# Self-attention step of a fused perceiver layer: normalising and transposing the next pair's rows one step earlier, and moving the gate's transpose behind the projections

## The chip, the cores and the metric

One core of one Trainium2 chip runs the whole kernel. The metric is the device time of that core in microseconds (us), as the median of several executions. The trace comes from one further, profiled execution. In it TensorE is PE (its weight loads are PEld), VectorE is DVE, ScalarE is ACT, GpSimd is POOL and SyncE is SP. Each engine works through its own queue of instructions in order, and the queues meet only at semaphores.

## What is computed

The input is 16 sequences of 64 rows and 256 features, with a context of 256 rows for each sequence. Three blocks follow one another: cross attention to the context, self attention with 16 heads of 16 features and a causal mask, and a feed-forward block of 8 experts, of which each picks its 256 best rows by a gate. The middle one is what the change touches, with the gate behind it:

```python
x = x + _L0_attn_ref(_layernorm(x), W_qkv, b_qkv, W_out, b_out)      # self attention
x = x + _L0_ffn_ref(_layernorm(x), Wg, W1, b1, W2, b2)               # gated experts

def _L0_attn_ref(x, W_qkv, b_qkv, W_out, b_out):
    qkv = (x @ W_qkv + b_qkv).reshape(b, s, h, 3 * hd)
    q, k, v = qkv[..., :hd], qkv[..., hd:2 * hd], qkv[..., 2 * hd:]
    logits = einsum('bshd,bkhd->bhsk', q, k) / sqrt(hd)
    logits = where(k_pos > q_pos, -inf, logits)
    out = einsum('bhsk,bkhd->bshd', softmax(logits), v).reshape(b, s, d)
    return out @ W_out + b_out

# gate of the experts: S = sigmoid(xt @ Wg).T, the CAP best rows of each expert
```

## The kernel before

Two sequences of 64 rows make one pair of 128 rows, one per partition, so there are NT = 8 pairs. The cross attention runs over the pairs, then the self attention runs over them, then the gate's search and the experts. The self attention is a pipeline with one step per pair. Step n computes the scores, the softmax and the values of pair n; it also prepares pair n+1 (normalised rows z1, transposed to z1T, projected to q, k and v), finishes pair n-1 (output projection, residual x3, its statistics), prepares the residual x2 and the statistics of pair n+2, and handles the gate of pair n-2 (normalised rows hh, transposed to hT, gate logits LG). `schedule` writes steps 0 and 1 out, runs steps 2 to 5 as a loop of two steps per turn, and writes steps 6 and 7 out. Step 7 prepares no further pair and has its own order, `attn_end`.

What sets the order inside a step is the order in which the code of each engine is written, in one `attn_step` per engine (lines 698, 1125, 1441 and 1708 for PE, DVE, ACT and POOL). Nothing reorders it afterwards. The names in it:

- PE: `attn_scores` (the causal mask at L597, then 16 small matmuls of q against the block-diagonal keys bdk at L603), `z1_transpose` (L612), `qk_project` (L621), `v_project` (L628), `prob_transpose_attn` (L682), `ao_transpose` (L638), `ao_project` (L644), `attn_values` (L674), `h_transpose` (L651), `gate_logits` (L665).
- DVE: `attn_max` (row maximum L1056 and its subtraction L1057, for each half of the heads), `z_attn` (z1, L1048), `z_ffn` (hh, L1106), `residual` (x2 and its statistics, L1039 to L1044), `block_keys` (L1065), `attn_evac_v` (L1076), `keep_logits` (copies LG away, L1110), `attn_residual` (x3 and its statistics, L1094 to L1100), `attn_norm` (L1085, L1086).
- ACT: `evac_z1T` (L1410), `evac_hT` (L1435), `evac_aoT` (L1427), `attn_exp` (L1423), `evac_sq` (L1415, L1417), `evac_aprobT` (L1439), `h_high` (L1431).
- POOL: `block_keys_low` (L1689), `link_pow` (a reciprocal square root on one column, L1697), `bias_residual` (L1700), `h_low` (L1705).

The accumulators are eight PSUM banks. S[0] and S[1] hold scores; R[0] holds z1's transpose, then v; R[1] holds q and k, and the transpose of hh; bank 6 holds both the output of the values (AO) and the gate's logits (LG); X (bank 7) holds the transpose and the projection of ao, in its first 256 columns only. Because AO and LG are in one bank, PE waits before `attn_values` of pair n until DVE has copied the logits of pair n-2 away:

```python
if second:
    pe.wait_ge(lg_set, n - 1 + 1)
attn_values(n, u, range(0, 8)).then_inc(apv_mm, 1)
```

`second` is true from step 2 on. `lg_set` starts at 1, so the wait of step n is met by `keep_logits(n - 2)` of the same step.

Of the kernel before, what the change touches and what calls it, by code (L numbers as in the profile page):

```python
# [10 lines left out]
P = 128  # L11
B, SQ, D = 16, 64, 256
SK = 256
PAIRS = B // 2
DK = D // P
# [6 lines left out]
NT = PAIRS  # L22
# [20 lines left out]
def build(nc, t, h_dram, out):  # L43
    ctx = ExitStack()
    with ctx:
# [21 lines left out]
        ident = sb("ident", [P, P])  # L67
# [95 lines left out]
        hh = [sb(f"hh{u}", [P, D]) for u in range(2)]  # L163
# [104 lines left out]
        AO = bank[6][:, 0:AH * (AD + 1)].rearrange("p (h e) -> p h e", h=AH)  # L268
        LG = bank[6][:, 3 * P:4 * P]
        X = bank[7]  # L270

        passed, half_set, idle_set = sem("passed"), sem("half_set"), sem("idle_set")
        block = ctx.enter_context(nc.Block())
# [127 lines left out]
        def _(pe):  # L401
# [188 lines left out]
            def attn_scores(n):  # L590

                pe.wait_ge(sqT_set, n + 1)
                pe.wait_ge(bdk_set, n + 1)
                at_least(pe, amax_step, 4 * n)
                pe.wait_ge(bdk_low_set, n + 1)
                for r in range(2):
                    mm(S[r][:, :], rep_id[:, :], causal[:, :, :], start=True, stop=False)  # L597

                for g in range(2):
                    for b in range(2):  # L600
                        for r in range(2):
                            rows = slice(64 * r, 64 * r + 64)
                            last = mm(S[r][64 * b:64 * b + 64, 4 * SQ * g:4 * SQ * (g + 1)],  # L603
                                      sqT[rows, g, 64 * b:64 * b + 64], bdk[rows, g, b, :, :], start=False, stop=(g == 1))
                            if g == 1 and b == 1:
                                last.then_inc(as_mm, 1)

            def z1_transpose(m):
                pe.wait_ge(z1_set, m + 1)
                at_least(pe, av_set, m)  # L610
                for c in range(DK):
                    last = tr(R[0][:, c * P:(c + 1) * P], z1[:, c * P:(c + 1) * P], ident[:, :])  # L612
                last.then_inc(z1T_mm, 1)

            def qk_project(m):

                pe.wait_ge(z1T_set, m + 1)
                for w in range(2):
                    for g in range(2):
                        for c in range(DK):  # L620
                            last = mm(R[1][:, (2 * w + g) * P:(2 * w + g + 1) * P], sw[:, w, c, g * P:(g + 1) * P],  # L621
                                      z1T[:, c, :], start=(c == 0), stop=(c == DK - 1))
                last.then_inc(qk_mm, 1)
# [7 lines left out]
            def ao_transpose(n):  # L631
                pe.wait_ge(ao_step, 2 * n + 2)
                if isinstance(n, int) and n == 0:
                    pe.wait_ge(wo_set, NT + 1)
                else:
                    pe.wait_ge(x3_step, 4 * n - 3)
                for c in range(DK):
                    last = tr(X[:, c * P:(c + 1) * P], ao[:, c * P:(c + 1) * P], ident[:, :])  # L638
                last.then_inc(aoT_mm, 1)
# [6 lines left out]

            def h_transpose(n, u):
                pe.wait_ge(h_set, n + 1)
                pe.wait_ge(bdk_set, min(n + 3, NT) if isinstance(n, int) else n + 3)
                for c in range(DK):  # L650
                    last = tr(R[1][:, c * P:(c + 1) * P], hh[u][:, c * P:(c + 1) * P], ident[:, :])  # L651
                last.then_inc(hT_mm, 1)

            def gate_logits(n, norms):
# [43 lines left out]
            def attn_step(n, u, load, proj, post, ahead, second):  # L698
                if not proj:
                    attn_end(n, u)  # L700
                    return
                attn_scores(n)
                if second:
                    h_transpose(n - 2, u)
                if proj:
                    z1_transpose(n + 1)
                if post:
                    ao_transpose(n - 1)
                if proj:
                    qk_project(n + 1)  # L710
                if second:
                    gate_logits(n - 2, n)
                prob_transpose_attn(n, 0)
                if proj:
                    v_project(n + 1)
                prob_transpose_attn(n, 1)
                if post:
                    ao_project(n - 1)
                pe.wait_ge(av_set, n + 1)
                at_least(pe, ao_step, 2 * n)  # L720
# [3 lines that stand above are left out]
# [159 lines left out]
        def _(dve):  # L883
# [239 lines left out]
                link(v.memset(base[0][:, :], 0), shift_step, 3)  # L1123

            def attn_step(n, u, load, proj, post, ahead, second):
                if second and proj:
                    z_ffn(n - 2, u, load - 2 - u)
                if proj and post:
                    z_attn(n + 1)
                attn_max(n, 0)  # L1130
                attn_max(n, 1)
                if not proj:
                    z_ffn(n - 2, u, load - 2 - u)
                if ahead:
                    residual(n + 2)
                if second and proj:
                    keep_logits(n - 2)
                if proj:
                    block_keys(n + 1)
                    attn_evac_v(n + 1, 1 - u)  # L1140
                if post:
                    attn_residual(n - 1, 1 - u, load - 2)
                attn_norm(n)
# [165 lines left out]
        def _(act):  # L1309
# [122 lines left out]

            def evac_hT(n):
                act.wait_ge(hT_mm, n + 1)
                a.copy(hT[:, :, :], R[1][:, 0:D].rearrange("p (c n) -> p c n", c=DK)).then_inc(hT_set, 1)  # L1435

            def evac_aprobT(n, g):
                act.wait_ge(apT_mm, 2 * n + g + 1)
                a.copy(aprobT[:, 4 * g:4 * g + 4, :], PT[g][:, :].rearrange("p (k n) -> p k n", k=4)).then_inc(apT_set, 1)  # L1439

            def attn_step(n, u, load, proj, post, ahead, second):
                if second and proj:
                    evac_hT(n - 2)
                if proj:
                    evac_z1T(n + 1)
                if post and proj:
                    evac_aoT(n - 1)
                attn_exp(n, 0)
                if not proj:
                    evac_aoT(n - 1)  # L1450
                attn_exp(n, 1)
                if proj:
                    evac_sq(n + 1)
                evac_aprobT(n, 0)
                evac_aprobT(n, 1)
                if second:
                    h_high(n - 2, u)
# [100 lines left out]
        def _(pool):  # L1558
# [147 lines left out]
                                h_h[:, bass.ds(n, 1), :].bitcast(FP32), ALU.subtract).then_inc(hl_set, 1)  # L1706

            def attn_step(n, u, load, proj, post, ahead, second):
                if proj:
                    block_keys_low(n + 1)  # L1710
                if ahead:
                    link_pow(a_rstd, a_veps, a_step, 4 * n + 12, ar_set)
                    bias_residual(n + 2)
                if post:
                    link_pow(f_rstd, f_veps, x3_step, 4 * n, fr_set)
                if second:
                    h_low(n - 2, u)
# [124 lines left out]
```

## Time and profile before

| what | value |
|---|---|
| median of 3 executions | 355.62 us (355.0 to 355.88) |
| the profiled execution: its time | 354.45 us |
| the profiled execution: its span, first to last instruction | 352.6 us |
| granted TensorE clock over the span | 0.989 of full speed |
| PE busy / DVE busy / ACT busy / POOL busy, of the span | 89% / 75% / 63% / 49% |
| self attention, steps 0 to 7 (mask of step 0 to mask of step 7) | 135.93 to 202.97 us of the span |

A time in a row is counted from the start of the span. A row of the timeline names the engine, the source line and the operation, what it writes and reads, and in brackets how long the engine stood idle before it and what it was waiting for. Busy time of PE overlaps from one matmul to the next, so the distance between two starts is the surer measure of what an item costs its engine.

### The profile page before, as it was taken

To read this page: it belongs to the slowest core of one execution; us is meant where nothing else is said; L and a number is where in the kernel's file an instruction comes from. 1 tells how busy PE (TensorE), PEld (TensorE's weight loads), DVE (VectorE), ACT (ScalarE), POOL (GpSimd) and SP (SyncE) were. 2 spreads that over 40 slices of the span, in tenths; PEclk is the share of its full clock that TensorE was granted. 3 is DMA by queue.
4 is the path that set the end of the run, shared out by engine and by line. 5 is a ranking of instruction groups with operands and counts; after the bars stand their busy time and mean duration, and the time that the engine had idled before them with its cause. 6 is when DMAs were issued, how large, how long until landed. Compare 5 with 4: busy or idle time off the path is not lost.

```text
span 352.6 us, 8709 instructions
## 1 busy us (share of the span) xinstructions
PE 314.4 (89%) x2990; PEld 264.8 (75%) x3001; DVE 264.4 (75%) x736; ACT 223.4 (63%) x447; POOL 173.0 (49%) x214
## 2 busy tenths in 40 slices
PE   8899899999999978889898967569998999999991
PEld 4588788888878856667677745128998999999991
DVE  3598877878768886789899875977688788766730
ACT  2467668576587667474544664402598988999770
POOL 2667856427254163334433324641456866685423
PEclk9999999999999999999999998999999999999997
DMA  6925425144162003920000011003628866966122
GB/s 206 366 59 148 64 92 149 7 146 96 53 156 37 22 0 127 337 76 17 31 30 15 31 46 45 1 2 85 216 39 275 233 194 211 302 167 176 17 30 30
DMA packets 28175, 38.22 MB, mean 108 GB/s; under 512 B 5168, under 2 KB 21680, under 8 KB 28144
## 3 DMA queue, kind: packets, MB, share of 16 engines
q1 hardware_dynamic: 25168, 33.88, 31.3%
q0 software_dynamic: 2976, 3.93, 6.1%
q8 instruction: 18, 0.29, 0.4%
q14 instruction: 13, 0.11, 0.1%
HBM read 33.60 MB, written 4.21 MB: 107 GB/s over the span
## 4 chain that ended last, share of the span: by engine, by line
PE 47%; DVE 16%; issue 13%; ACT 11%; DMA 5%; POOL 5%; POOLq 1%; SPq 0%; ACTq 0%; DVEq 0%
ACT hid_h L1542 4%; ACT bank L1543 4%; PE bank L845 3%; PE bank L482 3%; PE bank L493 3%; DMA shared<-rstd_dram 3%; PE bank L846 3%; PE bank L847 3%; PE bank L505 3%; DVE over L1160 3%; PE bank L459 2%; PE bank L830 2%; PE bank L832 2%; PE bank L831 2%; PE bank L418 2%
## 5 line engine op out<-in xcount | busy, mean ns | idle before, releaser
L1751 POOL DMA_INDIRECT out<-y,tok_out x16 | 29.8, 1863 | 34.0 <-ACT y L1513 31.8
L845 PE MATMUL bank<-w_h,hid_h 128*128 128x256 f32 x128 | 37.4, 292 | 2.2 <-DVE hid_l L1237 2.2
L1237 DVE TENSOR_TENSOR hid_l<-bank,hid_h 128x512 fp32r<-128x512 f32 x32 | 22.1, 692 | 21.8 <-ACT bank L1543 21.7
L1542 ACT ACTIVATE hid_h<-bank,b 128x256 fp32r<-128x256 f32 x64 | 33.0, 515 | 6.0 <-PE bank L832 5.7
L1319 ACT ACTIVATE arena<-arena,nmx 128x256 f32<-128x256 f32 x64 | 29.1, 502 | 11.8 <-DVE nmx L954 11.7
L830 PE MATMUL bank<-exT_h,w_h 128*128 128x256 f32 x128 | 36.3, 283 | 0.0
L846 PE MATMUL bank<-w_l,hid_h 128*128 128x256 f32 x128 | 35.7, 279 | 0.0
L847 PE MATMUL bank<-w_h,hid_l 128*128 128x256 f32 x128 | 35.6, 279 | 0.0
L831 PE MATMUL bank<-exT_l,w_h 128*128 128x256 f32 x128 | 35.6, 278 | 0.0
L832 PE MATMUL bank<-exT_h,w_l 128*128 128x256 f32 x128 | 35.6, 278 | 0.0
L1543 ACT ACTIVATE bank<-bank,b 128x256 f32<-128x256 f32 x64 | 31.6, 494 | 0.0
L1689 POOL TENSOR_TENSOR arena<-skT,head_rows 128x256 f32<-128x256 f32 x16 | 11.3, 729 | 32.7 <-ACT sqT L1417 32.7
L845 PEld LDWEIGHTS bank<-w_h,hid_h 128*128 128x128 f32 x128 | 24.0, 188 | 4.1 <-DVE hid_l L1237 3.9
L952 DVE TENSOR_SCALAR arena<-bank 128x512 f32<-128x512 f32 x32 | 21.9, 684 | 4.6 <-PE bank L482 4.2
L1573 POOL TENSOR_TENSOR c_rstd<-c_veps,minus_half 128x4 f32<-128x4 f32 x8 | 8.2, 1030 | 33.7 <-DVE c_veps L906 33.6
L1758 POOL TENSOR_TENSOR w_l<-shared,w_h 128x512 fp32r<-128x512 f32 x18 | 23.4, 1356 | 2.3 <-DVE thr L1186 1.6
L830 PEld LDWEIGHTS bank<-exT_h,w_h 128*128 128x128 f32 x128 | 24.2, 189 | 0.4 <-DVE exT_l L1295 0.4
L831 PEld LDWEIGHTS bank<-exT_l,w_h 128*128 128x128 f32 x128 | 24.1, 188 | 0.0
L846 PEld LDWEIGHTS bank<-w_l,hid_h 128*128 128x128 f32 x128 | 24.1, 188 | 0.0
L832 PEld LDWEIGHTS bank<-exT_h,w_l 128*128 128x128 f32 x128 | 24.0, 188 | 0.0
L847 PEld LDWEIGHTS bank<-w_h,hid_l 128*128 128x128 f32 x128 | 24.0, 188 | 0.0
L954 DVE TENSOR_REDUCE nmx<-arena 128x2 f32<-128x512 f32 x32 | 22.0, 686 | 1.1
(252 smaller groups left out, 969.7 us busy)
## 6 DMA issues: line engine op xcount, KB each, us to landing
shared<-in_w SPq DMA_DIRECT2D x16, 1024.0 KB, 9.0
shared<-in_ctxT SPq DMA_DIRECT2D x8, 512.0 KB, 7.1
shared<-in_ctx SPq DMA_DIRECT2D x8, 512.0 KB, 6.2
shared<-rstd_dram SPq DMA_DIRECT2D x7, 256.0 KB, 5.3
b<-in_b SPq DMA_DIRECT2D x8, 128.0 KB, 3.8
out<-x SPq DMA_DIRECT2D x8, 128.0 KB, 1.7
h_dram<-hh SPq DMA_DIRECT2D x8, 128.0 KB, 1.7
arena<-in_x SPq DMA_DIRECT2D x1, 640.0 KB, 8.8
```

Of the source, the lines that this page charges most:

```text
L830: mm(to, w1_h[u][:, c, cols], exT_h[:, c, :], start=(c == 0), stop=False)
L831: mm(to, w1_h[u][:, c, cols], exT_l[:, c, :], start=False, stop=False)
L832: last = mm(to, w1_l[u][:, c, cols], exT_h[:, c, :], start=False, stop=(c == DK - 1))
L845: mm(to, hid_h[:, f, cols], w2_h[u][:, f, :], start=(f == 0), stop=False)
L846: mm(to, hid_h[:, f, cols], w2_l[u][:, f, :], start=False, stop=False)
L847: last = mm(to, hid_l[:, f, cols], w2_h[u][:, f, :], start=False, stop=(f == FC - 1))
L1237: v.tensor_tensor(hid_l[:, fs, :], bank[k][:, :].rearrange("p (f n) -> p f n", f=2), hid_h[:, fs, :].bitcast(FP32), ALU.subtract).then_inc ...
L1319: last = a.activation(prob[:, h, :], prob[:, h, :], ACT.Exp, bias=nmx[:, h:h + 1])
L1542: a.activation(hid_h[:, f, :], features, ACT.Gelu, bias=bias)
L1543: last = a.activation(features, features, ACT.Gelu, bias=bias)
L1751: g.indirect_dma_start(out[:, :], bass.IndirectOffsetOnAxis(ap=tok_out[u][q][:, :], axis=0), y[u][q][:, :], None, compute_op=ALU.add).then ...
L1758: last = g.tensor_tensor(w1_l[u][:, :, cols], w1[u][:, :, cols], w1_h[u][:, :, cols].bitcast(FP32), ALU.subtract)
```

## The change

Nothing is computed differently; instructions move within the step, and one PSUM region changes.

- PE: `z1_transpose(n+1)` moves from behind the scores to the head of the step. `qk_project(n+1)` follows the scores directly. `h_transpose(n-2)` moves behind it, `v_project(n+1)` moves ahead of `ao_transpose(n-1)` and `gate_logits(n-2)`.
- `h_transpose` writes the second half of X in place of R[1] (for the last three pairs still R[1]), and no longer waits for `bdk_set`. `ao_transpose` writes the same bank and so gets a wait for `hT_set`, that is for ACT's copy of hT.
- DVE: `z_attn` for pair n+2 stands in step n behind the residual, the keys and values, in place of z_attn(n+1) at the head of step n. `z_ffn(n-2)` moves from ahead of `attn_max(n, 0)` to behind it. `attn_evac_v` and `block_keys` change places, and `keep_logits` moves behind both.
- ACT: `evac_hT` moves from the head of the step to behind the two exponentials, `evac_aoT` behind `evac_sq`.
- POOL: `link_pow` for a_rstd moves ahead of `block_keys_low`.

```diff
+        def h_half(n):
+            return R[1] if isinstance(n, int) and n >= NT - 3 else X[:, D:2 * D]
...
                     pe.wait_ge(x3_step, 4 * n - 3)
+                    if not isinstance(n, int) or n < NT - 2:
+                        pe.wait_ge(hT_set, n + 1)
...
                 pe.wait_ge(h_set, n + 1)
-                pe.wait_ge(bdk_set, min(n + 3, NT) if isinstance(n, int) else n + 3)
+                to = h_half(n)
...
+                z1_transpose(n + 1)
                 attn_scores(n)
+                qk_project(n + 1)
                 if second:
                     h_transpose(n - 2, u)
-                if proj:
-                    z1_transpose(n + 1)
+                prob_transpose_attn(n, 0)
+                v_project(n + 1)
                 if post:
                     ao_transpose(n - 1)
-                if proj:
-                    qk_project(n + 1)
                 if second:
                     gate_logits(n - 2, n)
-                prob_transpose_attn(n, 0)
-                if proj:
-                    v_project(n + 1)
                 prob_transpose_attn(n, 1)
...
             def attn_step(n, u, load, proj, post, ahead, second):
+                attn_max(n, 0)
                 if second and proj:
                     z_ffn(n - 2, u, load - 2 - u)
-                if proj and post:
-                    z_attn(n + 1)
-                attn_max(n, 0)
                 attn_max(n, 1)
...
                 if ahead:
                     residual(n + 2)
+                if proj:
+                    attn_evac_v(n + 1, 1 - u)
+                    block_keys(n + 1)
                 if second and proj:
                     keep_logits(n - 2)
-                if proj:
-                    block_keys(n + 1)
-                    attn_evac_v(n + 1, 1 - u)
+                if ahead:
+                    z_attn(n + 2)
                 if post:
                     attn_residual(n - 1, 1 - u, load - 2)
```

In the loop's second step PE's queue ran like this before (bank is any accumulator, z and probs are the rows and the softmax, arena with sqT the keys against the queries):

```order
L597 MATMUL bank<-causal,rep_id 128x512 x2
L603 MATMUL bank<-arena,sqT 64x256 x8
L651 MATMUL bank<-ident,hh 128x128 x2
L612 MATMUL bank<-ident,z 128x128 x2
L638 MATMUL bank<-ident,ao 128x128 x2
L621 MATMUL bank<-z1T,sw 128x128 x8
L665 MATMUL bank<-hT,wg_rep 128x128 x2
L682 MATMUL bank<-ident,probs 128x128 x4
L628 MATMUL bank<-sw,z1T 128x256 x2
L682 MATMUL bank<-ident,probs 128x128 x4
L644 MATMUL bank<-swo,aoT 128x256 x2
L674 MATMUL bank<-vbd,probs 64x34 x16
```

The same step of PE in the changed kernel (its lines stand 5 to 8 higher):

```order
L617 MATMUL bank<-ident,z 128x128 x2
L602 MATMUL bank<-causal,rep_id 128x512 x2
L608 MATMUL bank<-arena,sqT 64x256 x8
L626 MATMUL bank<-z1T,sw 128x128 x8
L659 MATMUL bank<-ident,hh 128x128 x2
L690 MATMUL bank<-ident,probs 128x128 x4
L633 MATMUL bank<-sw,z1T 128x256 x2
L646 MATMUL bank<-ident,ao 128x128 x2
L673 MATMUL bank<-hT,wg_rep 128x128 x2
L690 MATMUL bank<-ident,probs 128x128 x4
L652 MATMUL bank<-swo,aoT 128x256 x2
L682 MATMUL bank<-vbd,probs 64x34 x16
```

The transpose of z now stands between the previous step's values and this step's mask; the transposes of hh and ao have moved behind q and k, and behind v.

On DVE, in the loop's first step, the stretch from the statistics of x2 to the residual x3 ran like this before:

```order
L1043 TENSOR_SCALAR a_negmean<-a_mv 128x1
L1044 TENSOR_SCALAR a_veps<-a_mv 128x1
L1110 ISA
L1110 COPY gate_row<-bank 128x128
L1065 SCALAR_TENSOR_TENSOR arena<-bank,bqk,head_rows 128x256 x2
L1076 TENSOR_TENSOR vbd<-bank,bv 64x8x16 x4
L56 ISA
L1094 ISA
L1094 TENSOR_TENSOR x_0<-bank,arena 128x256
```

The same stretch of DVE in the changed kernel:

```order
L1048 TENSOR_SCALAR a_negmean<-a_mv 128x1
L1049 TENSOR_SCALAR a_veps<-a_mv 128x1
L1081 TENSOR_TENSOR vbd<-bank,bv 64x8x16 x4
L1070 SCALAR_TENSOR_TENSOR arena<-bank,bqk,head_rows 128x256 x2
L1115 ISA
L1115 COPY gate_row<-bank 128x128
L1053 TENSOR_SCALAR z<-arena,a_negmean,a_rstd 128x256
L56 ISA
L1099 ISA
L1099 TENSOR_TENSOR x_0<-bank,arena 128x256
```

The copy of the gate's logits now stands behind the values' and the keys' copies, and z has come in behind it.

## Rows read from the trace of the kernel before

**Rows 1.** Busy time by stretch (PE, PEld, DVE, ACT, POOL, clock, DMA): loop, end.

```profile
180.00:190.00 10.00, 9.02 (x97) 7.23 (x97) 9.09 (x27) 4.85 (x14) 3.86 (x6) 1.00 0.08 26
...
212.00:214.00 2.00, 2.00 (x7) 1.64 (x8) 0.21 (x1) 0.05 (x1) 0.00 (x0) 0.51 0.18 66
```

**Rows 2.** Timeline of DVE: start, us, line, operation, [idle before]; from steps 2, 5, 6.

```profile
156.59 0.41 DVE L1106 TENSOR_SCALAR hh<-x,f_negmean,f_rstd 128x256 f32<-128x256 f32 x1 [0.24 <-POOL f_rstd L1697]
...
157.24 0.69 DVE L1056 TENSOR_REDUCE amx<-bank 128x8 f32<-128x512 f32 x1
...
182.87 0.42 DVE L1094 TENSOR_TENSOR x<-bank,arena 128x256 f32<-128x256 f32 x1
...
184.25 0.25 DVE L1085 RECIPROCAL asum<-bank 128x16 f32<-128x16 f32 x1
...
184.99 0.81 DVE L1106 TENSOR_SCALAR hh<-x,f_negmean,f_rstd 128x256 f32<-128x256 f32 x1
185.72 0.40 DVE L1048 TENSOR_SCALAR z<-arena,a_negmean,a_rstd 128x256 f32 x1
186.04 0.68 DVE L1056 TENSOR_REDUCE amx<-bank 128x8 f32<-128x512 f32 x1
...
188.69 0.41 DVE L1039 TENSOR_TENSOR arena<-arena  x1
...
190.18 0.29 DVE L1110 COPY gate_row<-bank 128x128 f32 x1
190.38 0.87 DVE L1065 SCALAR_TENSOR_TENSOR arena<-bank,bqk,head_rows 128x256 f32<-128x256 f32 x2
191.16 1.19 DVE L1076 TENSOR_TENSOR vbd<-bank,bv 64x128 f32<-64x128 f32 x4
192.44 0.42 DVE L1094 TENSOR_TENSOR x<-bank,arena 128x256 f32<-128x256 f32 x1
...
195.62 0.68 DVE L1056 TENSOR_REDUCE amx<-bank 128x8 f32<-128x512 f32 x1
```

**Rows 3.** Timeline of PE in step 5, to the mask of step 6.

```profile
185.85 0.44 PE L651 MATMUL bank<-ident,hh 128*128 128x128 f32 x2 [0.58 <-DVE hh L1106]
186.18 0.44 PE L612 MATMUL bank<-ident,z 128*128 128x128 f32 x2
186.45 0.38 PE L638 MATMUL bank<-ident,ao 128*128 128x128 f32 x2
187.08 2.05 PE L621 MATMUL bank<-z1T,sw 128*128 128x128 f32 x16 [0.24 <-ACT z1T L1410]
...
192.11 1.13 PE L674 MATMUL bank<-vbd,probs 128*64 128x34 f32 x32
193.40 0.38 PE L597 MATMUL bank<-causal,rep_id 128*128 128x512 bf16 x1 [0.16 <-issue]
```

**Rows 4.** The chain that ended last, in step 0: values behind their wait.

```profile
143.30 0.14 issue
143.44 0.57 PE bank L674 x13
```

**Rows 5.** Timeline of PE, the item behind those values of step 0.

```profile
144.50 0.44 PE L466 MATMUL bank<-ident,on 128*128 128x128 f32 x2
```

**Rows 6.** Timeline of PE, the mask of step 7.

```profile
202.97 0.38 PE L597 MATMUL bank<-causal,rep_id 128*128 128x512 bf16 x1 [0.16 <-issue]
```

**Rows 7.** Timeline of DVE, the first maximum of step 7.

```profile
204.43 0.69 DVE L1056 TENSOR_REDUCE amx<-bank 128x8 f32<-128x512 f32 x1 [0.51 <-PE bank L603]
```

**Rows 8.** Timeline of ACT in step 5, the second exponential.

```profile
188.81 0.63 ACT L1423 ACTIVATE probs<-probs 128x512 f32<-128x512 f32 x1 [0.69 <-DVE probs L1057]
```

**Rows 9.** Timeline of POOL in step 5.

```profile
184.93 0.72 POOL L1705 TENSOR_TENSOR hid_l<-hh,hid_h 128x256 f32 x1
190.29 1.41 POOL L1689 TENSOR_TENSOR arena<-skT,head_rows 128x256 f32<-128x256 f32 x2 [4.64 <-ACT sqT L1417]
...
192.18 0.73 POOL L1700 TENSOR_TENSOR arena<-arena,bo 128x256 f32 x1
```

More of the change, by code:

```diff
@@ L648, in h_transpose @@
                 pe.wait_ge(h_set, n + 1)
-                pe.wait_ge(bdk_set, min(n + 3, NT) if isinstance(n, int) else n + 3)
+                to = h_half(n)
                 for c in range(DK):
-                    last = tr(R[1][:, c * P:(c + 1) * P], hh[u][:, c * P:(c + 1) * P], ident[:, :])
+                    last = tr(to[:, c * P:(c + 1) * P], hh[u][:, c * P:(c + 1) * P], ident[:, :])
                 last.then_inc(hT_mm, 1)
@@ L1434, in evac_hT @@
                 act.wait_ge(hT_mm, n + 1)
-                a.copy(hT[:, :, :], R[1][:, 0:D].rearrange("p (c n) -> p c n", c=DK)).then_inc(hT_set, 1)
+                a.copy(hT[:, :, :], h_half(n)[:, 0:D].rearrange("p (c n) -> p c n", c=DK)).then_inc(hT_set, 1)
             def evac_aprobT(n, g):
@@ L1441, in attn_step @@
             def attn_step(n, u, load, proj, post, ahead, second):
-                if second and proj:
-                    evac_hT(n - 2)
                 if proj:
                     evac_z1T(n + 1)
-                if post and proj:
-                    evac_aoT(n - 1)
                 attn_exp(n, 0)
@@ L1451, in attn_step @@
                 attn_exp(n, 1)
+                if second and proj:
+                    evac_hT(n - 2)
                 if proj:
                     evac_sq(n + 1)
+                if post and proj:
+                    evac_aoT(n - 1)
                 evac_aprobT(n, 0)
@@ L1708, in attn_step @@
             def attn_step(n, u, load, proj, post, ahead, second):
+                if ahead:
+                    link_pow(a_rstd, a_veps, a_step, 4 * n + 12, ar_set)
                 if proj:
@@ L1711, in attn_step @@
                 if ahead:
-                    link_pow(a_rstd, a_veps, a_step, 4 * n + 12, ar_set)
                     bias_residual(n + 2)
```

## The prediction

> **What bounds the kernel now.** I read the busy time by stretch first, then the timelines of DVE and PE over one step, and last the single waits in them. In a stretch of 10 us in the loop DVE is busy 9.09 us and PE 9.02 us [rows 1]; neither leaves much room, so the question is which of them waits for the other. DVE's timeline in step 5 shows hardly a gap: residual x3, its statistics, the normalisation of ao, hh, z, the two maxima, x2, the logits' copy, keys, values, and the next x3 begins 9.57 us after the last (182.87 to 192.44) [rows 2]. Its only stall is at hh. PE's timeline does show gaps: 0.58 us ahead of the transpose of hh, released by DVE, and 0.24 us ahead of the q and k projection, released by ACT [rows 3]. So in the loop DVE sets the pace and PE waits for DVE. From the first maximum of step 2 (157.24) to that of step 6 (195.62) four steps take 38.38 us, 9.60 each [rows 2]. From step 6 to step 7 it is 8.81 us (195.62 to 204.43) [rows 2, 7], without x2 and with DVE waiting 0.51 us for PE's scores [rows 7]: there PE sets the pace.
>
> **What is removed.** PE's two waits, 0.58 + 0.24 = 0.82 us a step, go: z is ready a step early, and hh is transposed behind 2 us of projections. PE is not the engine that sets the pace in steps 2 to 5, so this is worth nothing by itself there. On DVE the saving is at hh: it takes 0.73 us to the start of z (184.99 to 185.72), and ended when POOL's h_low had ended (184.93 + 0.72 = 185.65) [rows 2, 9]; z, without a POOL instruction beside it, takes 0.32 us to the next start (185.72 to 186.04) and hh with POOL idle 0.41 us in all [rows 2]. Behind the first maximum hh comes 1.3 us later, when h_low is over, so DVE saves 0.73 - 0.32 = 0.41 us a step. DVE's own list then needs some 9.2 us.
>
> **What is added.** The wait that was harmless and becomes late is that of the values for the copy of the logits. Before, the copy stood ahead of keys and values' copies and ended at 190.18 + 0.29 = 190.47, while PE came to its values at 192.11 [rows 2, 3]: 1.64 us of slack. Now 0.78 us of keys and 1.22 us of values' copies and 0.32 us of hh stand ahead of it. Behind the waiting values PE has the transpose of z, the mask and the scores, and for those DVE waits at the next step's first maximum. That closes a ring from maximum to maximum, which I add up:
>
> On DVE, from the first maximum to the end of the copied logits: two maxima and two subtractions 2.65 us (186.04 to 188.69), hh between them 0.32, x2 and its statistics 1.49 (188.69 to 190.18), the values' copy 1.22 (its 1.19 and 0.03 to the next start), keys 0.78 (190.38 to 191.16), the logits' copy 0.29 [rows 2]. Sum 6.75 us.
>
> On PE, from there to the next first maximum: release to the first matmul of the values 0.14 us, as where the values waited in step 0 [rows 4]; values to mask 1.29 (192.11 to 193.40), the transpose of z that now lies between them 0.27 (186.18 to 186.45) [rows 3]; mask to maximum 1.46, as in step 7 where DVE did wait for it (202.97 to 204.43) [rows 6, 7]. Sum 3.16 us.
>
> The ring is 6.75 + 3.16 = 9.91 us, over the 9.60 of now by 0.31. It is run through four times between steps 2 and 6: 4 x 0.31 = 1.24 us. The other engines stay beside it. DVE's list of 9.2 us leaves it waiting some 0.7 us a step. POOL's keys and residual come a bit later, but have 1.7 us (their end at about 191.70 against the mask at 193.40 [rows 3, 9]), and ACT's copies have PE's wait to hide in.
>
> Bounds of the PE part. Nearest from below: the values cost 1.06 us to the next item in step 0 (143.44 to 144.50) [rows 4, 5], and a release can cost 0.05 us rather than 0.14 as from the end of hh (185.80) to its transpose (185.85) [rows 2, 3]; that makes 2.84 us, a ring of 9.59, and a change of 0. From above: the full 0.44 us of the transpose [rows 3] in place of 0.27, and 0.1 us more for its own waits; that makes 3.43, a ring of 10.18, and 4 x 0.58 = 2.3 us. I take 1.29, since those values were issued in the same steps, with the same waits behind them.
>
> The new wait of `ao_transpose` for hT: ACT copies hT behind the second exponential, which starts 2.77 us behind the first maximum (186.04 to 188.81) and lasts 0.63 [rows 2, 8]; with hh in the way that is 3.7 us, and 4.1 with the copy. PE would come to `ao_transpose` about 3.5 us behind the maximum (what it has ahead of it is 1.9 us of q and k and three items of 0.3 to 0.9). It waits some 0.6 us, inside the time that it has to wait for the logits in steps 2 to 5: nothing. In step 6, where there is no x2 and no z left, the ring is 9.91 - 1.49 - 0.27 = 8.15 us, under the 8.81 of now, and PE's own list decides again: its hh wait is gone, this one has come. I take +0.1 us there, between -0.3 and +0.3.
>
> Ahead of step 2: the first maximum of step 1 comes 0.27 us later by the transpose ahead of it, but DVE has no hh and z ahead of its first maximum in step 2; against each other some -0.1 to +0.1, taken as 0. Step 7 and all that follows keep their order, so the shift reaches the end whole. Sum: 1.24 + 0.1 = about +1.3 us, from 354.45 to about 355.8 for a profiled execution. The median of the runs is 1.17 us above the profiled one (355.62), so the forecast for it is 356.9 us.
>
> **A rule against the change.** The rows say that hh, with POOL's h_low beside it, ends only when that has ended [rows 2, 9]. Now z stands where POOL works through its keys and then the residual: with z at 6.7 us behind the maximum (192.7 on step 5's clock), POOL's residual (192.18, 0.73 us) [rows 9] is beside it or just over. The Trainium skill, "SBUF — State Buffer", section "Who interferes with whom", says that the port pair which VectorE and GpSimd share is held by one of them for a whole instruction while the other is blocked. By it z would lose up to 0.7 us, or up to 0.4 us of DVE's saving; in the ring of the sum z does not stand, so the sum stays, and by it only the faster rival below loses its gain.
>
> **Rivals.** (1) DVE's list stays the pace, and PE's values wait for nothing that matters: ring under 9.2 us. For it: DVE is busy 9.09 of 10 us, and it loses hh's stall. Against it: the PE part would have to fit into 9.2 - 6.75 = 2.45 us, under its lower bound of 2.84. It would give 4 x -0.4 = -1.6 us, 354.0. 0.10. (2) The ring closes but PE's part is at its lower bound, or DVE's saving at hh is eaten by z at POOL: nothing moves, between -0.4 and +0.6 us, about 355.7. 0.25. (3) PE now stands idle in one piece ahead of the values, and the clock drops. For it: it does drop right behind the self attention, to 0.51 (1.2 GHz of 2.4) [rows 1]. Against it: PE stays busy some 8.7 of 10 us in the loop. One such stretch of 2 us costs about 1 us, and two or three bring +3, 358.9. 0.05. (4) The change doesn't do what it says, if z could not be had a step ahead: its column from POOL is done half a step before z's new place, so this has no chance of its own.
>
> **How the numbers follow.** My forecast, the ring between +0.6 and +2.3 us, has 0.60; its middle is 356.9. 0.3% of 355.62 is 1.07 us, about what a measurement can tell from no change. Of the 0.60 some 0.49 lies above it, 0.11 below. Faster by more: 0.10, all of rival 1. Slower by more: 0.49 + 0.05 = 0.54. Within: 0.25 + 0.11 = 0.36. The range reaches from 355.0 (part of rival 2's gain side) to 358.2 (the upper bound and the last step's +0.3) and leaves rival 1 and rival 3 out.
>
> **What would show it.** In the profile after, steps 2 to 5: the distance of first maxima 9.9 us; ahead of each of the values of steps 2 to 6 a wait of PE of about 0.6 us, released by DVE's copy into gate_row; ahead of each first maximum a wait of DVE of 0.3 to 0.9 us, released by the scores; the waits for hh and z1T gone or under 0.1 us; about 0.6 us of PE ahead of `ao_transpose`, released by ACT's hT; hh back at 0.41 us. The forecast is wrong if DVE has no wait at the first maximum (then rival 1 or 2), and its size is off if values to mask with the transpose takes other than 1.56 us. It is also off if the slow clock behind step 7 begins at another place, which I can't tell from here.

## The result, and the profile after

The changed kernel takes 356.5 us (median of 20 executions, 355.08 to 358.82), the kernel before on the same chips 355.08 us (20 executions). The ratio is 1.0042, with a 95% interval of 1.0023 to 1.0061: slower by 1.4 us by the medians, between 0.8 and 2.2 us by the interval. The profiled span went from 352.6 to 354.2 us.

DVE's timeline of the changed kernel, one step from first maximum to first maximum (start, us, line, operation, [idle before]), to be read beside [rows 2]:

```profile
187.79 0.69 DVE L1061 TENSOR_REDUCE amx<-bank 128x8 f32<-128x512 f32 x1 [0.62 <-PE bank L608]
...
189.12 0.40 DVE L1111 TENSOR_SCALAR hh<-x,f_negmean,f_rstd 128x256 f32<-128x256 f32 x1
...
190.76 0.41 DVE L1044 TENSOR_TENSOR arena<-arena  x1
...
192.25 1.19 DVE L1081 TENSOR_TENSOR vbd<-bank,bv 64x128 f32<-64x128 f32 x4
193.47 0.87 DVE L1070 SCALAR_TENSOR_TENSOR arena<-bank,bqk,head_rows 128x256 f32<-128x256 f32 x2
194.26 0.28 DVE L1115 COPY gate_row<-bank 128x128 f32 x1
194.46 0.72 DVE L1053 TENSOR_SCALAR z<-arena,a_negmean,a_rstd 128x256 f32 x1
...
196.76 0.42 DVE L1091 TENSOR_TENSOR ao<-bank,asum 128x256 f32<-128x256 f32 x1
197.80 0.69 DVE L1061 TENSOR_REDUCE amx<-bank 128x8 f32<-128x512 f32 x1 [0.61 <-PE bank L608]
```

DVE, which waited for nothing at its first maximum before, now waits 0.6 us for the scores (0.4 us in the step over the loop's turn, that is from the second step of one pass of the loop to the first of the next). hh is back at 0.40 us, while z has grown to 0.72. PE's timeline of the same step, to the mask of the next one, to be read beside [rows 3]:

```profile
187.67 2.05 PE L626 MATMUL bank<-z1T,sw 128*128 128x128 f32 x16
189.58 0.44 PE L659 MATMUL bank<-ident,hh 128*128 128x128 f32 x2
...
191.92 0.41 PE L646 MATMUL bank<-ident,ao 128*128 128x128 f32 x2 [0.47 <-ACT hT L1440]
...
194.79 1.13 PE L682 MATMUL bank<-vbd,probs 128*64 128x34 f32 x32 [0.72 <-DVE gate_row L1115]
195.85 0.44 PE L617 MATMUL bank<-ident,z 128*128 128x128 f32 x2
196.13 0.59 PE L602 MATMUL bank<-causal,rep_id 128*128 128x512 bf16 x2
```

The waits for hh and z1T are gone. In their place stand 0.47 us ahead of the transpose of ao and 0.72 us ahead of the values, released by DVE's copy into gate_row. It is one of four alike, in steps 2 to 5, as PE's waits from step 2 to step 6 show in sum (engine, line, released by: us in total, times, longest):

```profile
PE bank L682 <- DVE gate_row L1115: 2.9, 4, 0.7
```

Read from the same timelines, the way of the first maximum through the pipeline:

| us between first maxima | step 0 to 2 | 2 to 6 | 6 to 7 | 0 to 7 |
|---|---|---|---|---|
| before | 18.60 | 38.38 (9.60 each) | 8.81 | 65.79 |
| changed | 18.82 | 40.05 (10.01 each) | 8.99 | 67.86 |
| forecast of the difference | 0 | +1.24 | +0.1 | +1.3 |
| measured difference | +0.22 | +1.67 | +0.18 | +2.07 |

The 9.60 us of before are a mean: three steps take 9.52 to 9.58 us, and the one over the loop's turn 9.75. In the changed kernel all four take 10.01 or 10.02.

For the ends of these stretches, here are DVE's rows of the changed kernel at steps 0, 2 and 7:

```profile
138.93 0.69 DVE L1061 TENSOR_REDUCE amx<-bank 128x8 f32<-128x512 f32 x1
...
157.75 0.69 DVE L1061 TENSOR_REDUCE amx<-bank 128x8 f32<-128x512 f32 x1
...
206.79 0.69 DVE L1061 TENSOR_REDUCE amx<-bank 128x8 f32<-128x512 f32 x1 [0.58 <-PE bank L608]
```

The stretch is 2.07 us longer, but the span only 1.6 us. What is missing lies behind step 7, at a slow clock in the profile of before: from the first maximum of step 7 to the first matmul of the gate's search the kernel before takes 14.61 us and the changed one 13.80. The changed kernel also reached step 0 0.3 us later (138.93 against 138.64). Before, the granted clock stood at 0.51 from 212 to 214 us [rows 1]; here is the same stretch of the changed kernel, and the projection of ao for the last pair in the kernel before and in the changed one:

```profile
212.00:214.00 2.00, 1.05 (x14) 0.53 (x10) 1.09 (x3) 1.99 (x3) 1.24 (x2) 1.00 0.19 62
```

```profile
211.83 1.92 PE L644 MATMUL bank<-swo,aoT 128*128 128x256 f32 x4 [0.69 <-ACT aoT L1427]
```

```profile
214.19 1.13 PE L652 MATMUL bank<-swo,aoT 128*128 128x256 f32 x4 [0.70 <-ACT aoT L1432]
```

Whether the change took that clock away is a question for the experiments.

### The profile page after: what moved, and what is told of

Its sections match the earlier page's. It is cut to its first block, busy times and chain, and to the rows that moved or that the text cites. A ratio compares the mean times of both kernels' runs of the same rounds, so it can differ in the third digit from the quotient of the medians.

```text
span 354.2 us, 8708 instructions
## 1 busy us (share of the span) xinstructions
PE 315.6 (89%) x3001; PEld 264.3 (75%) x3001; DVE 264.9 (75%) x736; ACT 222.1 (63%) x447; POOL 173.0 (49%) x214
## 4 chain that ended last, share of the span: by engine, by line
PE 51%; DVE 23%; ACT 9%; issue 8%; DMA 5%; POOL 1%; DVEq 1%; SPq 1%; POOLq 1%; ACTq 0%
PE bank L850 4%; PE bank L487 3%; ACT hid_h L1547 3%; PE bank L498 3%; PE bank L851 3%; PE bank L852 3%; ACT bank L1548 3%; DMA shared<-rstd_dram 3%; PE bank L510 3%; DVE amx L1061 3%; DVE over L1165 3%; PE bank L835 2%; PE bank L464 2%; PE bank L837 2%; PE bank L836 2%
## 5 line engine op out<-in xcount | busy, mean ns | idle before, releaser
L1428 ACT ACTIVATE probs<-probs 128x512 f32<-128x512 f32 x16 | 10.1, 631 | 25.1 <-DVE probs L1062 25.1
```

## The experiments

Theory 1 is the prediction's: a ring runs from DVE's first maximum through the logits' copy to PE's values, the transpose of z, mask and scores, and back to the next maximum. Rivals are the port that DVE and POOL share, the new wait for hT, and the late copy taken by itself. Below, an engine's list is the sum of what it has to do in one step without any wait; a ring leads from an instruction through several engines back to the same instruction one step later.

### The logits' copy between values and keys

```diff
                 if proj:
                     attn_evac_v(n + 1, 1 - u)
+                if second and proj:
+                    keep_logits(n - 2)
+                if proj:
                     block_keys(n + 1)
-                if second and proj:
-                    keep_logits(n - 2)
```

> The changed kernel with one edit: DVE copies the gate's logits between the values' copy and the keys' copy, not behind both. Theory 1 (the ring from maximum to maximum through the logits' copy sets the pace): the copy ends 0.79 us earlier, so the ring falls from the 10.01 us of the changed kernel to 9.22, under DVE's own list, which then sets the pace: 187.79 to 197.80 less the wait of 0.61, that is 9.40 us. First maxima 9.4 us apart, PE's wait ahead of the values under 0.1 us, DVE's wait for the scores gone. Against the kernel before: start +0.5, four steps -0.8, last step +0.2, so about 0 (ratio 0.999 to 1.001). Theory 2 (the shared port of DVE and POOL at z, or the new wait for hT, sets the pace): the first maxima stay 10.0 us apart and the ratio stays 1.004.

Measured: 355.24 us, ratio to before 0.9984 (0.9958 to 1.0009). From step 2 to 6 it takes 37.93 us, 9.48 each: three steps of 9.39 to 9.42 and the one over the loop's turn 9.70. DVE's timeline of one step:

```profile
177.43 0.69 DVE L1061 TENSOR_REDUCE amx<-bank 128x8 f32<-128x512 f32 x1
...
183.10 0.29 DVE L1115 COPY gate_row<-bank 128x128 f32 x1
183.43 0.88 DVE L1070 SCALAR_TENSOR_TENSOR arena<-bank,bqk,head_rows 128x256 f32<-128x256 f32 x2
184.22 0.60 DVE L1053 TENSOR_SCALAR z<-arena,a_negmean,a_rstd 128x256 f32 x1
...
186.85 0.69 DVE L1061 TENSOR_REDUCE amx<-bank 128x8 f32<-128x512 f32 x1
```

No wait is left at the maximum, and the step is 9.42 us where 9.4 was worked out from DVE's list. One line moved past two instructions gives back the whole loss. PE still waits 0.5 us for hT in this kernel and z is still held at 0.60 us, so neither of these can have set the 10.01 us. This is what theory 1 asks and theory 2 excludes.

DVE's list of 9.42 us is only 0.11 us under the 9.53 of before, though hh takes 0.41 us less: z gives 0.20 of it back (0.52 to the next start, 184.22 to 184.74, for 0.32), and the logits' copy 0.13 (0.33 for 0.20).

### And ACT's copy of hT between the exponentials

On top of the edit above:

```diff
                 attn_exp(n, 0)
+                if second and proj:
+                    evac_hT(n - 2)
                 attn_exp(n, 1)
-                if second and proj:
-                    evac_hT(n - 2)
```

> As kl_mid, and ACT copies hT between the two exponentials, so that ao_transpose has no wait of 0.47 us ahead of it. Theory 1: in steps 2 to 5 DVE's list of 9.4 us stays the bound, nothing more comes; in step 6 PE's list is the bound and the wait goes: 9.0 us to about 8.5, so 0.5 us less than kl_mid (ratio to before about 0.998). Theory 2 (the wait for hT lies in the ring of every step): 0.47 us less in each of five steps, 2 us less than kl_mid, ratio 0.994.

Measured: 354.84 us, ratio 0.9981 (0.9951 to 1.0012), which can't be told from the one above. The trace can: step 2 to 6 is 37.94 us (was 37.93), step 6 to 7 is 8.61 us (was 8.96). So the wait for hT costs in the one step in which PE is the bound, 0.35 us where 0.5 was expected, and nothing in the others. There PE waits for the logits' copy in its place, up to 0.3 us ahead of the values, with DVE's list as the bound.

### The late copy in the kernel before

```diff
-                if second and proj:
-                    keep_logits(n - 2)
                 if proj:
                     block_keys(n + 1)
                     attn_evac_v(n + 1, 1 - u)
+                if second and proj:
+                    keep_logits(n - 2)
```

> The kernel before with one edit: the gate's logits are copied behind the keys' and values' copies, all else as before. Theory 1 (the late copy costs only because z, mask and scores and DVE's next maximum hang behind it in a ring): the copy ends at about 192.7 on the clock of before's step 5, PE's values start some 0.7 us later than 192.11, and DVE, which has hh, z and 2 us of residual and normalisation ahead of its next maximum, waits 0 to 0.3 us: steps of 9.6 to 9.9 us, in all 0 to +1.2 us, ratio 1.000 to 1.0035. Theory 2 (the late copy as such is the whole loss, whatever stands around it): steps of 10.0 us as in the changed kernel, +1.7 us or more, ratio 1.005.

Measured: 357.14 us, ratio 1.0034 (1.0003 to 1.0065). In DVE's and PE's timelines the values wait 0.6 us here too, and yet DVE waits for nothing at the loop's maxima:

```profile
184.45 1.13 PE L674 MATMUL bank<-vbd,probs 128*64 128x34 f32 x32 [0.61 <-DVE gate_row L1110]
```

```profile
183.91 0.29 DVE L1110 COPY gate_row<-bank 128x128 f32 x1
184.23 0.42 DVE L1094 TENSOR_TENSOR x<-bank,arena 128x256 f32<-128x256 f32 x1
...
187.42 0.68 DVE L1056 TENSOR_REDUCE amx<-bank 128x8 f32<-128x512 f32 x1
```

The four steps take 39.01 us, 0.16 each more than before. The copy costs DVE 0.32 us to the next start there (183.91 to 184.23), against 0.20 at its old place [rows 2]; that is most of it, and no wait. The wait of the values is absorbed: from the end of the copy (184.20) DVE has 3.22 us of its own work to the maximum at 187.42, with hh and its 0.81 us among it, and PE's part is over by then. In the changed kernel DVE has 2.65 us there (3.26 less the wait of 0.61), while PE has the transpose of z in addition. In the last step, where PE is the bound, it is not: 9.49 us, 0.68 more than before. So a wait of about the same length costs 0.16 us or less in one order and 0.53 in the other (the changed kernel against kl_mid). Theory 2 of this run, 10.0 us a step, is out; the whole costs 1.3 us between steps 0 and 7, a little above the 1.2 at which the expected range ended, and half of it comes in the last step, which the expectation did not list.

### The kernel before once more

> The kernel before, a second profile. The question is the slow clock behind the self attention, 0.51 at 212 to 214 us in the first profile of before and 1.00 in the one of the changed kernel. If the order of the self attention decides it, it comes at the same place again and the output projection of the last pair takes 1.9 us again. If it changes from one execution to the next, it may be away, and the projection takes 1.1 us.

Measured, one profile (355.64 us, span 353.9): its stretch from the maximum of step 0 to that of step 7 is 65.77 us, against 65.79 before. The projection of the last pair, in PE's timeline:

```profile
213.83 1.13 PE L644 MATMUL bank<-swo,aoT 128*128 128x256 f32 x4 [0.69 <-ACT aoT L1427]
```

The same program ran here without the slow clock at this place. From the first maximum of step 0 to the first matmul of the gate's search it took 79.56 us, and 80.40 in the first profile. So the slow clock there is worth 0.84 us and comes and goes from one execution to the next. Over the same stretch the changed kernel takes 81.66 us, 2.1 us more than this profile of before, where the two first spans differ by 1.6.

The slow clock was not gone from this execution. It stood further on, inside the gate's search: over 228 to 234 us the mean granted clock is 0.72. There DVE is busy 5.52 of 6 us, and the slow clock cost next to nothing: from the first matmul of the search to one behind that stretch (L761 at 238.72, before at 237.50) it is 18.50 us against 18.46. The span is longer than the first one all the same, since this execution reached its step 0 2.0 us later (140.66 against 138.64). Whether the change alters how often the slow clock comes is open: of the changed kernel's 20 executions 9 had a mean granted clock of 0.996 or more, of the 59 that the kernel before made beside the later experiments 11.

### Three terms of the ring, one by one

POOL's bias moved to the end of its step:

```diff
                 if proj:
                     block_keys_low(n + 1)
-                if ahead:
-                    bias_residual(n + 2)
                 if post:
                     link_pow(f_rstd, f_veps, x3_step, 4 * n, fr_set)
                 if second:
                     h_low(n - 2, u)
+                if ahead:
+                    bias_residual(n + 2)
```

> The changed kernel with POOL's bias moved to the end of its step, nothing else. z then isn't held up on DVE. Theory 1 (z stands outside the ring through the logits' copy): the distance of first maxima stays 10.0 us and DVE waits 0.9 us in place of 0.6 for the scores; only the way into step 2 gets shorter, 0.3 to 0.5 us between the first maxima of steps 0 and 2. Theory 2 (the shared port is what makes the changed kernel slower): the distance falls by the 0.33 us that z is held, to 9.7 us.

Measured, one profile (355.48 us): z falls from 0.72 to 0.41 us, and DVE waits 0.93 us in place of 0.61:

```profile
193.31 0.41 DVE L1053 TENSOR_SCALAR z<-arena,a_negmean,a_rstd 128x256 f32 x1
...
196.65 0.69 DVE L1061 TENSOR_REDUCE amx<-bank 128x8 f32<-128x512 f32 x1 [0.93 <-PE bank L608]
```

Steps 2 to 6 take 40.05 us, the same to the hundredth. The 0.31 us that POOL held z were hidden in the ring's wait. Steps 0 to 2 take 18.29 us in place of 18.82.

DVE's hh back ahead of the first maximum:

```diff
-                attn_max(n, 0)
                 if second and proj:
                     z_ffn(n - 2, u, load - 2 - u)
+                attn_max(n, 0)
```

> The changed kernel with DVE's hh back ahead of the first maximum. Theory 1: hh's 0.32 us leave the ring (maximum to logits' copy), and DVE has 0.6 us of waiting ahead of the maximum to hold it: distance of first maxima 10.01 - 0.32 = 9.7 us. Theory 2 (hh at the head meets POOL's h_low again and holds DVE up as in before): 10.0 us or more.

Measured, one profile (355.16 us): three steps of 9.82 to 9.84 us, one of 10.01 over the loop's turn, 39.49 in all. Neither 9.7 nor 10.0. DVE's timeline tells why:

```profile
186.59 0.81 DVE L1111 TENSOR_SCALAR hh<-x,f_negmean,f_rstd 128x256 f32<-128x256 f32 x1
187.32 0.68 DVE L1061 TENSOR_REDUCE amx<-bank 128x8 f32<-128x512 f32 x1
```

hh is held at 0.81 us by POOL again (its h_low runs from 186.53 to 187.26), and the maximum follows it without a wait. The ring lost its 0.32 us and fell below DVE's list, which with hh and z both held is 9.82 us. Both theories were half right: the ring gets shorter, and the port sets the next bound.

PE's transpose of z behind the scores:

```diff
-                z1_transpose(n + 1)
                 attn_scores(n)
+                z1_transpose(n + 1)
```

> The changed kernel with PE's transpose of z behind the scores again (z itself is still made a step ahead). Theory 1: the transpose leaves the ring between the values and the scores, 0.27 us: distance of first maxima 9.74 us; the q and k projection then waits some 0.3 us for ACT, outside the ring. Theory 2 (having z1T ahead of the scores is what helps, and its wait sits on the path): 10.0 us or more.

Measured, one profile: 39.07 us for the four steps, 9.77 each, where 9.74 was expected, with DVE waiting 0.36 us for the scores. This is the cleanest of the three: the transpose was put at 0.27 us, and the step loses 0.24. Its step 6 to 7 takes 9.69 us, 0.70 more than in the changed kernel. There is no x2 in that step, and DVE waits for v:

```profile
200.11 1.20 DVE L1081 TENSOR_TENSOR vbd<-bank,bv 64x128 f32<-64x128 f32 x4 [1.33 <-PE bank L633]
```

In the changed kernel this wait is 0.63 us. PE projects v later by the transpose and by the 0.46 us that it now waits for z1T behind it. The execution as a whole took 358.26 us, more than the changed kernel's median, though its stretch from step 0 to 7 is shorter (67.13 us): its clock was slow twice behind that, at 0.72 over 206 to 212 us and 0.57 over 214 to 218 us. The claim rests on the loop's steps alone.

### The two halves of the change, each alone

The gate's half: z, its transpose and hh at their old places, hh's transpose and hT behind the projections, the logits copied between values and keys. On the changed kernel's code this is:

```diff
-                z1_transpose(n + 1)
                 attn_scores(n)
+                z1_transpose(n + 1)
...
-                attn_max(n, 0)
                 if second and proj:
                     z_ffn(n - 2, u, load - 2 - u)
+                if proj and post:
+                    z_attn(n + 1)
+                attn_max(n, 0)
...
-                    block_keys(n + 1)
                 if second and proj:
                     keep_logits(n - 2)
-                if ahead:
-                    z_attn(n + 2)
+                if proj:
+                    block_keys(n + 1)
```

> Only the gate's half of the change: hh transposed behind the q and k projection into X's free half, with ACT's copy of hT behind the exponentials; z and its transpose stand where they stood before, and hh too; the logits are copied between values and keys. Theory 1 (DVE's list sets the pace of before, and PE's waits for hh are worth nothing): the list has the same items as before, hh held to 0.8 us by POOL again, so first maxima 9.6 us apart, DVE's list without a wait, and only the step without x2 may differ; ratio 0.999 to 1.002. Theory 2 (PE's 0.8 us of waits for hh and z1T were on the path): 0.6 us less a step, ratio 0.992.

Measured: 357.82 us, ratio 1.0085 (1.0057 to 1.0112), against the expected 0.999 to 1.002. A miss, and DVE's timeline shows a wait that I had not listed:

```profile
193.96 1.20 DVE L1081 TENSOR_TENSOR vbd<-bank,bv 64x128 f32<-64x128 f32 x4 [0.43 <-PE bank L633]
```

With z late again v is ready no sooner than before (PE projects it from 192.89 to 193.92, 4.6 us behind the first maximum), but DVE now asks for it ahead of the keys, 4.2 us behind the maximum. Two steps take 10.15 and 10.16 us, and the one over the loop's turn 10.34. So PE's waits for z and z1T (1.1 and 0.46 us a step here) do cost as soon as DVE asks for v early; with v asked for behind the keys, as before, they did not show at DVE. One step took 11.81 us. In it the clock fell (stretches ahead of it, of it, and behind it):

```profile
168.00:178.00 10.00, 8.35 (x91) 6.79 (x92) 8.38 (x25) 5.55 (x12) 3.86 (x6) 1.00 0.07 25
178.00:184.00 6.00, 5.54 (x31) 5.23 (x31) 3.52 (x10) 2.79 (x7) 1.56 (x3) 0.72 0.06 22
184.00:194.00 10.00, 8.28 (x92) 6.63 (x93) 8.78 (x26) 4.49 (x11) 2.71 (x5) 1.00 0.08 26
```

That is 1.7 us of slow clock inside the loop, in one profile, after steps in which PE waited 1.1 us for z and 0.5 us for z1T. It is not all of the loss: without it the stretch from step 0 to 7 (70.26 us) is still 2.8 us longer than before.

The other half, z a step ahead and its transpose ahead of mask and scores, with all of hh as before:

```diff
+                z1_transpose(n + 1)
                 attn_scores(n)
                 if second:
                     h_transpose(n - 2, u)
-                if proj:
-                    z1_transpose(n + 1)
...
-                if proj and post:
-                    z_attn(n + 1)
...
                     attn_evac_v(n + 1, 1 - u)
+                if ahead:
+                    z_attn(n + 2)
...
+                if ahead:
+                    link_pow(a_rstd, a_veps, a_step, 4 * n + 12, ar_set)
                 if proj:
                     block_keys_low(n + 1)
                 if ahead:
-                    link_pow(a_rstd, a_veps, a_step, 4 * n + 12, ar_set)
                     bias_residual(n + 2)
```

> Only the other half: z made a step ahead on DVE behind the values' copy, transposed ahead of mask and scores, POOL's power for it ahead of the keys; hh, its transpose and the logits' copy as before. Theory 1: nothing leaves DVE's list (hh is still held at the head), z comes beside POOL's keys and bias and may be held by up to 0.35 us; the ring through the logits' copy has 0.79 + 1.22 + 0.32 us less than in the changed kernel and is far from the path. First maxima 9.6 to 9.95 us apart, ratio 1.000 to 1.004. Theory 2 (the transpose of z ahead of the scores costs by itself): 0.27 us more a step wherever the copy stands, at least 9.9 us, and DVE waiting for the scores.

Measured: 356.78 us, ratio 1.0068 (1.0042 to 1.0094), above the 1.000 to 1.004 expected. The steps are 9.94 to 9.96 us and 10.14 over the loop's turn, at the upper end of the 9.6 to 9.95 expected, and DVE does not wait at the loop's maxima, as it would by theory 2. Its list has grown, because POOL now holds z (0.70 us to the next start for 0.32) and still holds hh (187.25 - 186.05 = 1.20 us from ao to the maximum):

```profile
183.69 0.66 DVE L1047 TENSOR_SCALAR z<-arena,a_negmean,a_rstd 128x256 f32 x1
184.39 0.43 DVE L1093 TENSOR_TENSOR x<-bank,arena 128x256 f32<-128x256 f32 x1
...
186.05 0.42 DVE L1085 TENSOR_TENSOR ao<-bank,asum 128x256 f32<-128x256 f32 x1
187.25 0.68 DVE L1055 TENSOR_REDUCE amx<-bank 128x8 f32<-128x512 f32 x1
```

The rest of the miss lies ahead of the loop, which was not added up: from step 0 to 2 it takes 19.37 us, 0.77 more than before.

So each half alone is slower than the kernel before; it takes both, and the copy ahead of the keys, to be no slower.

### A version that beats both

The changed kernel with all three mends: the logits' copy ahead of the keys, hT's copy between the exponentials, POOL's bias last.

> As kl_mid_ht, and POOL adds the bias to the residual at the end of its step, so that z on DVE has no POOL instruction beside it. In kl_mid_ht the first maxima are 9.42 us apart with z at 0.6 us. Theory 1 (DVE's own list sets the pace there, and z is held up by POOL): z falls to 0.40 us, to 0.32 to the next start, the distance to 9.1 to 9.2 us; with the start of the loop (z of step 1 was held 0.9 us) some 1.3 to 1.6 us less than kl_mid_ht, ratio to before about 0.994. Theory 2 (PE's list, or a ring through the probabilities, is just behind at 9.4): z gets short but the distance stays 9.4 and the ratio 0.998.

Measured: 353.56 us against 355.41, ratio 0.9943 (0.9918 to 0.9968). Steps 2 to 6 take 37.21 us, 9.23 to 9.25 each and 9.50 over the loop's turn; 64.13 us from step 0 to step 7, 1.7 less than before. DVE's timeline of a step, with z at 0.40 us and no wait:

```profile
185.11 0.69 DVE L1061 TENSOR_REDUCE amx<-bank 128x8 f32<-128x512 f32 x1
...
191.91 0.40 DVE L1053 TENSOR_SCALAR z<-arena,a_negmean,a_rstd 128x256 f32 x1
...
194.34 0.69 DVE L1061 TENSOR_REDUCE amx<-bank 128x8 f32<-128x512 f32 x1
```

That is the 9.2 us which the prediction gave as DVE's own list with hh free. The distance came out slightly above the 9.1 to 9.2 expected, in the mean 9.30.

What was not run is the kernel before with only POOL's h_low moved away from hh. By these rows that could spare DVE the same 0.41 us a step, so it is not shown that the gain needs the reordering.

## Why the prediction came out, point by point

- **DVE sets the pace before, PE's 0.82 us of waits are worth nothing by themselves.** kl_mid bears it out: these waits are gone there, and the steps are shorter by 0.11 us, which DVE's items account for within 0.03. gate_alone sets its limit: where DVE asks for v ahead of the keys, PE's longer waits do cost. The gain from hh on DVE (0.41 us) was real as well, 0.81 to 0.40 us, but in the changed kernel it lies in DVE's wait, and in kl_mid z and the logits' copy give 0.33 us of it back.
- **DVE's part of the ring, 6.75 us.** From 187.79 to the end of the copy, 194.26 + 0.28 = 194.54: 6.75 us.
- **PE's part, 3.16 us.** Measured 197.80 - 194.54 = 3.26. Release to values is 0.25 us (194.54 to 194.79), not 0.14: this is the mis-sized term. Values to maximum is 3.01 us, against 1.29 + 0.27 + 1.46 = 3.02.
- **Four times through.** The ring of 10.01 us less 9.60 gives 1.67 us, not 1.24. It was also right that other work hides in it. For z at POOL bias_late shows it. For hT's wait the trace of the changed kernel says so, as PE still comes to the values 0.7 us early behind it; kl_mid_ht shows that it costs nothing where DVE's list is the bound.
- **The signs.** hh at 0.40 us, the waits for hh and z1T gone, 0.47 us ahead of the transpose of ao and 0.4 to 0.6 us at DVE's maxima all came. The wait ahead of the values was forecast for steps 2 to 6 and came in steps 2 to 5 alone: in step 6 the values start without one.
- **The way into step 2, taken as 0: wrong.** It is +0.22 us. The first maximum of step 1 comes 0.22 us later, about as forecast (0.27), but the gain of about as much that was to follow up to step 2 did not come: 9.21 us in both kernels. The step that failed is the sentence that z does not stand in the ring and the rule of the port leaves the sum alone. That holds from step 2 on. In step 1 nothing waits for logits, and there z is late: it took 0.92 us, POOL's bias beside it, and PE's transpose waited 0.54 us for it:

```profile
154.70 0.92 DVE L1053 TENSOR_SCALAR z<-arena,a_negmean,a_rstd 128x256 f32<-128x256 f32 x1
```

```profile
153.36 1.42 POOL L1694 TENSOR_TENSOR arena<-skT,head_rows 128x256 f32<-128x256 f32 x2
154.74 0.74 POOL L1705 TENSOR_TENSOR arena<-arena,bo 128x256 f32<-128x256 f32 x1
```

```profile
155.76 0.43 PE L617 MATMUL bank<-ident,z 128*128 128x128 f32 x2 [0.54 <-DVE z L1053]
```

  With the bias moved away this stretch is 0.53 us shorter, 8.69 us from step 1 to 2. By the Trainium skill, "SBUF — State Buffer", "Who interferes with whom", VectorE waits while GpSimd holds the port pair that they share; the trace agrees, since z ended (155.62) just behind POOL's bias (155.48) in this row, and took 0.41 us in bias_late, where the bias was gone. Which of the two was there first the rows don't settle: z's start is noted 0.04 us ahead of the bias's, while POOL's keys ran until 154.78.
- **Step 6 to 7, +0.1: measured +0.18.** The wait for hT stands on PE's path there, as said, and kl_mid_ht takes 0.35 us of it away.
- **The sum.** Forecast +1.3 us, by the traces 2.07 us up to step 7, by the medians 1.4 us between 0.8 and 2.2. The medians can't tell the two apart. The executions with a mean granted clock of 0.996 or more speak for the larger one: 9 of the changed kernel have a median of 355.93 us, 11 of the kernel before, made beside the later experiments and not side by side with these, 353.98. The terms all erred to the same side, 0.77 us too low in sum, so the forecast of 0.37% against the measured 0.42% looks better than the terms deserve. The forecast of 356.9 us came within 0.4 us by luck too: it started from 355.62, and with more executions the kernel before has 355.08.
- **Rivals.** Rival 1 would need PE's part under 2.45 us; it was 3.26. Rival 2, PE's part at its lower bound of 2.84, did not come either; z was held by POOL, 0.72 us for 0.40, but inside DVE's wait. Rival 3, the clock, did not occur in the changed kernel's profile, but it did inside the loop of gate_alone, where PE's waits are longer.

## What to carry to other kernels

When a stage is reordered, look first at the waits that were met long before they were asked for: here the copy of the logits had 1.64 us of slack, lost 2.3 us of place, and became the bound, while the two waits that the reordering removed stood on an engine that was not setting the pace. Add the items up around the loop, from an instruction back to the same one a step later, and not only per engine; the step is the larger of the longest list and the longest ring. Whether a new wait costs depends on what is queued behind it: some 0.6 us of waiting cost nothing by itself in the loop where hh, held at 0.81 us, still stood between the copy and the next maximum on DVE, and set the pace where hh was gone from there and PE had a transpose more to do. It also works the other way: PE's waits for z were free until DVE asked for v earlier (gate_alone).

## What the runs showed of the hardware

- The slow clock behind the self attention comes in some executions and not in others of one and the same kernel: 1.92 and 1.13 us for the same four matmuls of the kernel before, worth 0.84 us up to the search. It stood there in four of the twelve profiles (before, kl_mid, bias_late, z1_behind), and inside the loop in one (gate_alone, 1.7 us). In the gate's search, where before_again had it, it cost 0.04 us. A difference of 1 us between two single profiles of this kernel means little until that stretch is compared.
- A wait on PE that DVE's copy ends cost 0.25 us from the end of the copy to the first matmul of the values (changed kernel 194.54 to 194.79, before_kl_late 184.20 to 184.45); where ACT ended it, in step 0, it was 0.14 us [rows 4].
- Two DVE instructions from SBUF to SBUF, hh and z (128x256 fp32), took 0.40 or 0.41 us with POOL idle. Where a POOL instruction (the bias or h_low) had 0.34 us or more to run when they started, they ended 0.14 to 0.16 us behind its end, in all twelve profiles between 120 and 220 us, whichever place in the step they stood at: 0.49 to 0.92 us. With under 0.1 us of it left they took 0.40 or 0.41 us.
